# Projected value rows copied straight into the resident value buffer, with the store waits taken from the end of the projection stage

### What does this kernel compute?

```python
q, k, v = [split_heads(x @ W + b) for W, b in ((Wq, bq), (Wk, bk), (Wv, bv))]  # x normalised in the kernel
# local: query block i (128 tokens) attends to keys in [i*128 - 64, (i+1)*128 + 64)
scores = einsum("nhbqd,nhbkd->nhbqk", qb, kb) / sqrt(d)
scores = where(valid, scores, NEG)
ctx = einsum("nhbqk,nhbkd->nhbqd", softmax(scores), vb)
# global: token 0, the 62 queries of largest norm and token 2047 attend to all keys
idx = concat([0], top_k(norm(q), 62), [2047])
g_ctx = softmax(take(q, idx) @ k.T / sqrt(d)) @ v
ctx = ctx.at[idx].set(g_ctx)
```

### What does the change do?

Value rows no longer go to DRAM. From the row buffer each tile's two halves are copied by DMA into the two slots of `vall` that hold them; the wrapped slot `NT + 1` gets its halves from the first and the last tile. The zero pads are written in `vall` itself by POOL. The four `v_group` loads and the two loads of slot `NT + 1` in local attention are gone, and so are the waits for stores at the end of the projections: each wait now stands before the first reader (a quarter's stacks, the first value matmul, the first gather of q rows). For this `vall` and the buffers that stores still read live across both stages, and scratch tiles of both stages, `probs` and `cx` among them, are put into `y`, which is free until later.

```diff
--- before.py
+++ after.py
@@ -138,6 +138,12 @@
 
 NQ = 4
 QT = NT // NQ
+RR = 4
+
+
+def rows_out(t):
+
+    return 16 * (2 * (t // RR + 1) + (t % RR == 0) + (t == NT - 1))
 
 
 def project(nc, g, Wq, bq, Wk, bk, Wv, bv):
@@ -155,16 +161,12 @@
         mv = sb("mv", [P, NT, 2])
         ve = sb("ve", [P, NT])
         sd = sb("sd", [P, NT])
-        xn = sb("xn", [P, 2, H])
-        xnT = sb("xnT", [P, 2, CT, P])
-        qkf = sb("qkf", [P, 2, 2 * CT, P])
-        rest = sb("rest", [P, 2, 2 * CT, P])
-        parts = sb("parts", [P, 3, 2 * CT, T], BF16)
-        sq = sb("sq", [P, 2, CT, P])
-        RR = 4
-        vrow = sb("vrow", [P, RR, NH, VW])
-        qrow = sb("qrow", [P, RR, H])
-        zero = sb("zero", [HALF, NH * VW])
+        xn = g.y[:, 0:2, :]
+        xnT = g.y[:, 2:4, :].rearrange("p s (c i) -> p s c i", c=CT)
+        qkf = g.y[:, 4:8, :].rearrange("p (s a) (c i) -> p s (a c) i", s=2, c=CT)
+        rest = g.y[:, 8:12, :].rearrange("p (s a) (c i) -> p s (a c) i", s=2, c=CT)
+        parts, vrow, qrow, vall = g.parts, g.vrow, g.qrow, g.vall
+        sq = g.y[:, 12:14, :].rearrange("p s (c i) -> p s c i", c=CT)
         psT = pb("psT", [P, 2, 512])
         psQK = pb("psQK", [P, 2, 2 * CT * P])
         psV = pb("psV", [P, 2, 512])
@@ -172,16 +174,13 @@
         psR = psRN[:, :, 0:H]
         psN = lambda t: psRN[t // QT * VW:(t // QT + 1) * VW, t % 2, H:H + P]
         (loaded, biases, preset, normed, turned, xT_ready, qk_done, v_done, qk_ready, part1, rest1, part2,
-         part3, squared, norm_done, norms_copied, v_ready, qT_done, q_ready, zeroed) = [sem(n) for n in (
+         part3, squared, norm_done, norms_copied, v_ready, qT_done, q_ready) = [sem(n) for n in (
              "loaded", "biases", "preset", "normed", "turned", "xT_ready", "qk_done", "v_done", "qk_ready",
              "part1", "rest1", "part2", "part3", "squared", "norm_done", "norms_copied", "v_ready",
-             "qT_done", "q_ready", "zeroed")]
+             "qT_done", "q_ready")]
         stats_ready, aggregated, spread_ready, sd_ready, scale_ready = [sem(n) for n in (
             "stats_ready", "aggregated", "spread_ready", "sd_ready", "scale_ready")]
-        parts_out = [sem(f"parts_out{q}") for q in range(NQ)]
-        v_out = [sem(f"v_out{u}") for u in range(RR)]
-        q_out = [sem(f"q_out{u}") for u in range(RR)]
-        pads_out = sem("pads_out")
+        parts_out, v_out, q_out = g.parts_out, g.v_out, g.q_out
         kq = g.qk_dram.rearrange("i (m h d) t -> i m h d t", m=2, d=HD)
         QW = QT * P
         with nc.Block() as block:
@@ -206,16 +205,18 @@
                     sp.dma_start(bqk[:, CT * i:CT * (i + 1)], m.rearrange("(c p) -> p c", p=P),
                                  allow_slow_non_contiguous=True).then_inc(biases, 16)
                 sp.dma_start(bvb[:, :], bv.rearrange("(a n) -> a n", a=1).to_broadcast([P, H])).then_inc(biases, 16)
-                sp.wait_ge(zeroed, 1)
-                sp.dma_start(g.v_dram[0:HALF, :], zero[:, :]).then_inc(pads_out, 16)
-                sp.dma_start(g.v_dram[HALF + T:TP, :], zero[:, :]).then_inc(pads_out, 16)
                 for t in range(NT):
                     u = t % RR
                     sp.wait_ge(q_ready, t + 1)
                     sp.dma_start(g.q_dram[t * P:(t + 1) * P, :], qrow[:, u, :]).then_inc(q_out[u], 16)
                     sp.wait_ge(v_ready, t + 1)
-                    sp.dma_start(g.v_dram[t * P + HALF:(t + 1) * P + HALF, :],
-                                 vrow[:, u, :, :].rearrange("p h w -> p (h w)")).then_inc(v_out[u], 16)
+                    row = vrow[:, u, :, :].rearrange("p h w -> p (h w)")
+                    sp.dma_start(vall[HALF:P, t, :], row[0:HALF, :]).then_inc(v_out[u], 16)
+                    sp.dma_start(vall[0:HALF, t + 1, :], row[HALF:P, :]).then_inc(v_out[u], 16)
+                    if t == 0:
+                        sp.dma_start(vall[HALF:P, NT + 1, :], row[0:HALF, :]).then_inc(v_out[u], 16)
+                    if t == NT - 1:
+                        sp.dma_start(vall[0:HALF, NT + 1, :], row[HALF:P, :]).then_inc(v_out[u], 16)
                     if t % 2:
                         b = t // 2
                         sp.wait_ge(part3, t + 1)
@@ -225,11 +226,6 @@
                                 parts[:, i, :, b * 2 * P:(b + 1) * 2 * P]).then_inc(parts_out[t // QT], 16)
                     if QT < t <= 2 * QT:
                         first_stacks((t - 1) // QT - 1, (t - 1) % QT)
-                for s in (*q_out, *v_out):
-                    sp.wait_ge(s, 16 * NT // RR)
-                sp.wait_ge(pads_out, 32)
-                for s in parts_out:
-                    sp.wait_ge(s, 16 * 3 * QT // 2)
 
             @block.gpsimd
             def _(pool):
@@ -244,7 +240,10 @@
                 pool.memset(vrow[:, :, :, :], 0.0).then_inc(preset, 1)
                 pool.wait_ge(preset, 4)
                 pool.memset(vrow[:, :, :, SUM:SUM + 1], 1.0).then_inc(preset, 1)
-                pool.memset(zero[:, :], 0.0).then_inc(zeroed, 1)
+                pool.memset(vall[0:HALF, 0, :], 0.0).then_inc(preset, 1)
+                pool.wait_ge(preset, 6)
+                pool.memset(vall[HALF:P, NT, :], 0.0).then_inc(preset, 1)
+                pool.wait_ge(preset, 7)
                 for t in range(NT):
                     u, cols = t % 2, slice(t * P, (t + 1) * P)
                     pool.wait_ge(qk_ready, t + 1)
@@ -311,7 +310,7 @@
                     if i - 1 < NT:
                         dve.wait_ge(v_done, t + 1)
                         if t >= RR:
-                            dve.wait_ge(v_out[t % RR], (t // RR) * 16)
+                            dve.wait_ge(v_out[t % RR], rows_out(t - RR))
                         dve.tensor_tensor(
                             vrow[:, t % RR, :, 0:HD], psV[:, v, 0:H].rearrange("p (h d) -> p h d", d=HD),
                             bvb[:, :].rearrange("p (h d) -> p h d", d=HD), ALU.add).then_inc(v_ready, 1)
@@ -429,11 +428,11 @@
         nmax = sb("nmax", [P, RS, HG])
         zero = sb("zero", [P, HG])
         mparts = sb("mparts", [P, RS, MW], BF16)
-        probs = sb("probs", [P, 2, HG, 2, P])
+        probs = g.y[:, 0:8, :].rearrange("p (s h) (b i) -> p s h b i", s=2, b=2)
         oT = sb("oT", [P, 2, P])
         rden = sb("rden", [P, 2, HG])
         CR = 16
-        cx = sb("cx", [P, CR, HG, HD])
+        cx = g.y[:, 8:12, :].rearrange("p k (r h d) -> p (k r) h d", h=HG, d=HD)
         vals = sb("vals", [P, SLOTS])
         place1 = sb("place1", [P, SLOTS], U32)
         place1f = sb("place1f", [P, SLOTS])
@@ -465,7 +464,6 @@
              "gq_step", "gq_split")]
         table_out, cand_in, picked, gathered, gq_out = [sem(n) for n in (
             "table_out", "cand_in", "picked", "gathered", "gq_out")]
-        v_in = [sem(f"v_in{s}") for s in range(NG)]
         stack_in = [None] + [sem(f"stack_in{s}") for s in range(1, NG)]
         cx_out = [sem(f"cx_out{s}") for s in range(CR)]
         kq = g.qk_dram.rearrange("i (m h d) t -> i m h d t", m=2, d=HD)
@@ -496,19 +494,14 @@
 
             @block.sync
             def _(sp):
-                def v_group(hg):
-                    cols = slice(hg * HG * VW, (hg + 1) * HG * VW)
-                    sp.dma_start(vall[:, 0:NT + 1, cols],
-                                 g.v_dram[:, cols].rearrange("(k p) n -> p k n", p=P)).then_inc(v_in[hg], 16)
-
                 def stack(hg, c):
 
                     which, buf = (0, qst[:, hg % 2, :, :]) if c < len(COMBOS) else (1, kst[:, hg % 2, :, :])
                     load_stack(sp, buf, kq[:, which, heads_of(hg), :, :], which, T, HALF * which, stack_in[hg],
                                [c % len(COMBOS)])
 
-                v_group(0)
                 for q in range(1, NQ):
+                    sp.wait_ge(g.parts_out[q], 16 * 3 * QT // 2)
                     cols = slice(q * QT * P, (q + 1) * QT * P)
                     load_stack(sp, qst[:, 0, :, :], kq[:, 0, heads_of(0), :, cols], 0, QT * P, q * QT * P, g.first_in[q])
                     load_stack(sp, kst[:, 0, :, :], kq[:, 1, heads_of(0), :, cols], 1, QT * P, HALF + q * QT * P,
@@ -523,11 +516,6 @@
                     if i < 6:
                         stack(1, 2 * i)
                         stack(1, 2 * i + 1)
-                    if 6 <= i < 9:
-                        v_group(i - 5)
-                    if i == 9:
-                        sp.dma_start(vall[HALF:P, NT + 1, :], g.v_dram[HALF:P, :]).then_inc(g.mix_in, 16)
-                        sp.dma_start(vall[0:HALF, NT + 1, :], g.v_dram[T:T + HALF, :]).then_inc(g.mix_in, 16)
                     if i == TABLE + 1:
                         rows = g.table_dram.rearrange("(h c) o -> h (c o)", c=ROWLEN)
                         sp.wait_ge(first_step, 23)
@@ -615,6 +603,8 @@
                     for h in picks(n, GATHER_FROM):
                         if h == 0:
                             pool.wait_ge(picked, 16 * NH)
```

(25 more changed lines are left out.)

### What does the profiler show before the change?

One profiled execution on the slowest core, in us unless ns is written; L12 is line 12 of the kernel. 1 busy time (PEld: TensorE's weight loads), 2 busy tenths in 40 slices (PEclk: granted clock), 3 DMA queues, 4 the chain that ended last, 5 costly groups with the idle time before them and its releaser, 6 DMA issues. The chain is left out here.

```text
span 1412.2 us, 23565 instructions
## 1 busy us (share of the span) xinstructions
PE 1215.2 (86%) x8855; PEld 760.7 (54%) x8904; DVE 751.0 (53%) x1455; ACT 598.8 (42%) x984; POOL 209.9 (15%) x355
## 2 busy tenths in 40 slices
PE   6957799754999999468896799999989999999998
PEld 5834466442555666223342566666666455665557
DVE  5757867427321111268699687888766921111114
ACT  2436588423211222164687666677633311111112
POOL 5621273240260000223000101000100000000000
PEclk9979899775999999768998899999999999999999
DMA  4759445409510111320300211111152100000001
GB/s 149 229 180 216 107 107 117 97 4 342 205 60 19 45 45 45 111 89 10 56 1 1 51 45 38 38 44 46 36 139 63 53 0 0 0 1 1 0 0 60
DMA packets 100342, 100.71 MB, mean 71 GB/s; under 512 B 27998, under 2 KB 81790, under 8 KB 100238
## 3 DMA queue, kind: packets, MB, share of 16 engines
q1 hardware_dynamic: 97166, 94.93, 23.8%
q0 software_dynamic: 3072, 4.36, 1.2%
HBM read 69.58 MB, written 29.28 MB: 70 GB/s over the span
## 5 line engine op out<-in xcount | busy, mean ns | idle before, releaser
L2709 ACT ACTIVATE tl_gelu<-tl_G 128x512 f32<-128x512 f32 x64 | 38.2, 597 | 248.1 <-PE tl_U L2760 248.1
L2180 DVE SCALAR_TENSOR_TENSOR y<-y,sc_CBm 128x1024 f32<-128x1024 f32 x86 | 104.0, 1220 | 32.1 <-ACT y L2244 32.1
L2760 PE MATMUL tl_G<-tl_xT,tl_w1T 128*128 128x512 f32 x256 | 120.3, 592 | 0.0
L2760 PE MATMUL tl_U<-tl_xT,tl_w1T 128*128 128x512 f32 x256 | 120.3, 592 | 0.0
L2007 PE MATMUL si_B<-si_xnT,si_wT 128*128 128x512 f32 x256 | 115.4, 611 | 5.0 <-ACT ss_z L1938 4.4
L2279 PE MATMUL sc_D<-x 128*128 128x512 bf16 x208 | 66.4, 383 | 36.5 <-PEq L1651 14.3
L2562 DVE SCALAR_TENSOR_TENSOR ss_z<-tl_gelu,tl_U 128x512 f32<-128x512 f32 x32 | 22.0, 687 | 136.9 <-ACT tl_gelu L2709 136.9
L2244 ACT ACTIVATE y<-sc_D 128x1024 f32<-128x1024 f32 x86 | 86.4, 1029 | 7.4 <-PE sc_Yd L2330 6.6
L2007 PEld LDWEIGHTS si_B<-si_xnT,si_wT 128*128 128x128 f32 x256 | 49.4, 196 | 71.8 <-issue 60.4
L644 DVE TENSOR_REDUCE loc_nmax<-loc_psS 128x2 f32<-128x512 f32 (+1 forms) x128 | 79.6, 664 | 13.2 <-PE loc_psS L763 13.1
L1522 PE MATMUL ex_bank<-ex_wgu,ex_xnT 128*128 x184 | 82.9, 593 | 0.6 <-ACT ex_xnT L1407 0.6
(11 more groups left out here) (368 smaller groups left out, 2358.4 us busy)
## 6 DMA issues: line engine op xcount, KB each, us to landing
ex_wgu<-in_L_ffn_gate_up_proj SPq DMA_DIRECT2D x8, 1024.0 KB, 13.8
qst<-rest_qk SPq DMA_DIRECT2D x30, 256.0 KB, 4.7
kst<-rest_qk SPq DMA_DIRECT2D x30, 256.0 KB, 4.7
rest_qk<-proj_parts SPq DMA_DIRECT2D x24, 256.0 KB, 3.2
vall<-rest_v SPq DMA_DIRECT2D x4, 1088.0 KB, 8.4
rest_v<-proj_vrow SPq DMA_DIRECT2D x16, 256.0 KB, 2.5
ex_wd<-in_L_ffn_down_proj SPq DMA_DIRECT2D x8, 512.0 KB, 12.3
sc_gain<-rest_rep SPq DMA_DIRECT2D x16, 256.0 KB, 3.3
```

The costliest lines, as they stand in the source:

```text
L2180: dve.scalar_tensor_tensor(out=EX[n % ER], in0=EX[n % ER], scalar=1.0, in1=CBm[:, u, s % 2, s // 2, :].unsqueeze(1).to_broadcast([P, GV, P ...
L2709: act.activation(gelu[:, n % 2, :], G[n % 2][:, :], ACT.Gelu_apprx_tanh).then_inc(gelu_ready, 1)
L2760: mm = pe.matmul(bank[:, :], w1T[:, i, c, j * P:(j + 1) * P], xT[:, q % 2, c, :], start=(c == 0), stop=(c == CT - 1))
```

### What were the times without the change?

| what | value |
|---|---|
| time, median of 3 runs | 1413.68 us (1413.45 to 1414.91) |
| profiled execution, its own time | 1413.97 us |
| span of its trace | 1412.2 us |
| PE busy over the span | 1215.2 us (86%) |
| DVE busy | 751.0 us (53%) |
| ACT busy | 598.8 us (42%) |
| 20 to 84 us (projections): PE, DVE, POOL busy | 57.25, 41.92, 37.08 us |
| 84 to 96 us (start of local attention): PE, DVE busy | 4.21, 6.12 us |
| 96 to 125 us: PE, DVE busy | 23.39, 27.27 us |
| 125 to 160 us: PE, DVE busy | 24.27, 24.23 us |

### Faster or slower?

Faster: a run takes 0.62% less time than it did.

The changed kernel takes 1405.99 us (median of 6 runs, 1402.84 to 1408.40) against 1413.57 us for the kernel before (1411.23 to 1414.91). The ratio is 0.9938, 95% interval 0.9924 to 0.9952: it is faster by 0.6%, 7.6 us. The profiled execution took 1404.00 us with a span of 1402.2 us.

What follows compares the result with a forecast made beforehand. At the seam the kernel was taken to be bound by SyncE's ordered DMA issues, not by an engine. Savings of 4.8 us there and 8.5 us at the candidates sum to 13.3 us, giving 1400.4 us, range 1395 to 1407.

Steps and rivals of the forecast that it cites:

- The candidates' term: At the second search: without 3.3 MB of value loads the candidates arrive before step 17, saving VectorE's 8.5 us wait.
- The seam's term: Between projections and local attention: 3.3 + 0.4 + 2.3 - 1.2 = 4.8 us go before the second quarter's stacks.
- the 1.2 us given to SyncE's extra issuing: At the seam: one added value copy per tile, two for the last, at 0.44 us each, cost about 1.2 us.
- The other terms of the seam: At the seam: 3.3 us of store waits, 0.4 us of value load issue and 2.3 us of stack issue go.
- the case that SyncE's queue is full from the stack loads alone: At the candidates: the saving shrinks to a few us and 1406 us results; no chance of its own given.
- The strongest way to a slower kernel: In the projections: copies fill SyncE's queue, VectorE waits about 1 us at most of 16 tiles; 1418 us, slower 0.04.

### Why the time fell by 7.6 us, and what of the forecast held

The main cause of the measured gain is that VectorE no longer stands 8.5 us for the candidates of the norm search. They travel in SyncE's single ordered queue, and before the change three value loads of 1088 KB each and the stores stuck behind them (8.48, 3.27 and 4.07 us) kept SyncE from issuing that transfer until 139.57 us; without them no context store there took more than 0.58 us and the transfer goes out at 126.75 us, before VectorE needs it. Moving these loads behind the candidates in the old kernel, with nothing else changed, gave 1405.45 us, the same as the whole change (1405.99 us). Sending the value rows through DRAM again and leaving the store waits out brought an 8.80 us wait back and took 1412.38 us, not to be told from the kernel before.

The forecast was 1400.4 us as the sum of two terms, 4.8 us at the seam between projections and local attention and 8.5 us at the candidates; 13.3 us in all, and 7.6 us came.

- The candidates' term held. The forecast said that the transfer would arrive before step 17 and all 8.5 us would go. From the seam to the second search the changed kernel gained 8.7 us (0.66 us behind when TensorE (PE) resumes with the second quarter, 8.01 us ahead at the search). The forecast put SyncE's long store down to stack and value loads together; the stack loads alone did not do it, since behind them the stores took 0.58 us at most.
- The seam's term failed, and the step that failed is the 1.2 us given to SyncE's extra issuing. It counted only the copies of the last two tiles, as if SyncE were idle ahead of them. It was mis-sized: SyncE's last issue ended 5.5 us later (86.16 against 80.68 us). The issues of a pair of tiles took 5.9 us (73.70 to 79.62 us) against 3.9 us before (0.55 + 0.76 + 0.32 + 0.43 + 1.85), and the lag left by the first quarter's twelve stack loads, which the old kernel had worked off to 0.3 us at tile 11, was still 4.5 us there and was never worked off: the last tile's q row, ready at 77.86 us, was issued at 81.93 us. A copy of half a tile, 128 KB, took 0.50 or 0.60 us to issue (medians of the two halves), no less than the 256 KB store that it replaced (0.44 us).
- The other terms of the seam were nearly right: the time from SyncE's last issue to the next stage fell from 3.3 to 0.4 us (2.9 freed), the value load's 0.4 us went, and the six stacks behind it issued in 4.55 and not 6.06 us (1.5 freed, 2.3 expected). So 5.5 - 2.9 - 0.4 - 1.5 = +0.7 us: the seam got 0.7 us longer and not 4.8 us shorter, which is what TensorE's first matmul of the second quarter shows (96.66 against 96.00 us).
- Part of the good number is luck. The time lies 1 us inside the upper end of the forecast range of 1395 to 1407 us. The forecast had also named 1406 us, but for the case that SyncE's queue is full from the stack loads alone and the candidates' term shrinks; the time matches, the reason doesn't, for that term came in full and the seam's failed.
- The removed waits are not worthless. With them put back the kernel took 1410.11 us, and the time from SyncE's last issue to the next stage's stacks grew by 2.8 us (0.39 to 3.19 us). With the value rows through DRAM, leaving them out brought the second search 1.7 us forward (141.48 against 143.18), less than at the stage's start, since a value load still stood ahead of the stacks and six of them took 7.38 us to issue. In the changed kernel they pay for the copies.
- The strongest way to a slower kernel, the queue filling and VectorE waiting for row buffers at each tile, which the forecast priced at 1418 us, came true in its first half only. SyncE did fall behind, but four row buffers were nearly enough: VectorE waited for them once, 0.5 us.
- That SyncE's issuing set the seam is shown by giving the same 34 copies to ScalarE: TensorE resumed 3.5 us earlier than in the changed kernel and the time was 1401.50 us. That is close to the forecast's number, but not by its terms: at the seam this kernel gained 2.8 us over the kernel before (93.19 against 96.00 us) and not 4.8. Whether the DMA queue of their own, through which ScalarE's copies go, has a part in it was not told apart. The Trainium skill, page "DMA: Bandwidth & Descriptors", section "Issuing engines are not separate DMA queues", says that starting transfers from several engines saves only the issuing sequencer's time, which it calls usually small beside the transfer; the run agrees that this time can be saved, but here it was no small part, it was the limit (3.5 us).

Two things stay open. One is what happens beyond local attention: at its last step the profiled execution of the changed kernel leads by 7.2 us and at its end by 10.0 us, and with the copies on ScalarE these are 9.3 and 9.5 us; this part differs from execution to execution, so the terms are read from single executions and good to some tenths of a us at best. The other is what exactly holds SyncE in one store for 8.48 us. That the delay goes with the value loads ahead in the queue is shown by moving them, the mechanism isn't.

### What carries over to other kernels?

Where one engine issues all transfers in order, count its issue time per tile as you count an engine's busy time, and look at whether it is ever idle: an issue added in every tile moves the end by its length times all tiles since the engine was last idle, less the idle time that it fills. Here SyncE waited 6.4 us for rows and parts between 43 us and the end of the projections before the change, and with it nearly not at all after 43 us. Look for small transfers that a compute engine waits for behind bulk loads nobody needs yet; moving the loads behind them gave the old kernel its 8.5 us with a change of order alone. When a change has two parts, cost them apart: here one paid for the other.

### What did the runs show of the hardware that was not expected?

- Issue time does not follow the bytes. A 256 KB store of 128 rows took 0.43 to 0.95 us from SyncE (median 0.44), a 128 KB copy of 64 rows within the on-chip memory 0.46 to 1.49 us into the upper 64 partitions (median 0.50) and 0.58 to 0.63 us into the lower ones (median 0.60). From ScalarE the same two copies had medians of 0.47 and 0.62 us.
- An issue can hold its engine far longer than its usual length. A context store usually took 0.32 to 0.58 us to issue. The stores issued right behind a value load of 1088 KB took 8.48, 3.27 and 4.07 us, and 1.77, 3.57 and 4.28 us where the loads were moved behind the candidates; right behind the stack loads of 256 KB alone none took more than 0.58 us.
- The three copies that ScalarE issued in its last tile took 0.47, 0.91 and 0.88 us, and ScalarE stood for 2.03 us ahead of its next instruction; in the four tiles ahead, with two copies each, it stood for the 1.02 us for which POOL would have kept it waiting anyway.
